# Four transformer layers in one kernel: products ahead of scores, an earlier projection for plain wide slots, context and modulation spread over slots, and transposes in two row tiles

## The diff under test

Six edits, in one diff.

1. PE's loop has `apply_probs` and `apply_probs8` ahead of `scores`, and DVE's has `divide` ahead of `take_top`.
2. `lead` is 2 for all items, so plain wide quads are projected two slots ahead; their norms move with them.
3. `turn` issues 16 transposes instead of 8: each block's rows 0 to 63 into one bank and rows 64 to 127 into the other, by turns, and signals once at the end. ACT's two exponent instructions read a bank each and write 8 pieces of 64 columns.
4. The 22 blocks of the modulation are projected in three parts of 6, 8 and 8 blocks in slots 1, 5 and 9.
5. The context's statistics come in slots 9, 13, 17 and 23, its scaling on POOL in slots 12, 16, 20 and 26, its transposes in slots 13, 17, 21 and 27.
6. `mask_k` signals after each of its four masks, and the scores of a quad wait for theirs.

```diff
 def lead(i):
 
-    return 1 if is_wide(i) and not is_rope(i) else 2
+    return 2
...
-CTX_NORM_AT = {16 + p: p for p in range(PAIRS)}
-MOD_SLOT = 3
-MOD_CUT = 1
+CTX_STATS_AT = {9: 0, 13: 1, 17: 2, 23: 3}
+CTX_SCALE_AT = {12: 0, 16: 1, 20: 2, 26: 3}
+CTX_NORM_AT = {13: 0, 17: 1, 21: 2, 27: 3}
+
+MOD_PARTS = [(0, 1), (1, 4), (4, 8), (8, SUBS)]
+MOD_AT = {1: 1, 5: 2, 9: 3}
...
                 for v in range(QUADS):
-                    last = nc.gpsimd.tensor_scalar(k_masked[e % 2][:, v, :], k8[e % 2][:], small_part("head_mask")[:, v:v + 1],
-                                                   zero[:], ALU.mult, ALU.add)
-                last.then_inc(k_masked_ready, 1)
+                    nc.gpsimd.tensor_scalar(k_masked[e % 2][:, v, :], k8[e % 2][:], small_part("head_mask")[:, v:v + 1],
+                                            zero[:], ALU.mult, ALU.add).then_inc(k_masked_ready, 1)
...
                 k, i = QUAD_NO[n], QUAD[n][0]
+                act.wait_ge(turned_ready, k + 1)
+                if k >= 2:
+
+                    act.wait_ge(heads_ready, k - 1)
                 for half in range(2):
-                    act.wait_ge(turned_ready, 2 * k + half + 1)
-                    if half == 0 and k >= 2:
-
-                        act.wait_ge(heads_ready, k - 1)
-                    nc.scalar.activation(probsT[k % 2][:, 4 * half:4 * half + 4, :],
-                                         ring(("turned", n, half)).rearrange("p (j n) -> p j n", n=P), ACT.Exp,
+                    nc.scalar.activation(probsT[k % 2][:, :, HALF * half:HALF * half + HALF],
+                                         ring(("turned", n, half)).rearrange("p (j n) -> p j n", n=HALF), ACT.Exp,
                                          scale=float(HEAD[layer_of(i)]) ** -0.5).then_inc(probs_ready, 1)
...
-                if n in QUAD:
-                    take_top(n)
                 if n - 2 in WIDE_NO:
                     divide(n - 2)
                 if n in QUAD:
+                    take_top(n)
                     shift(n)
...
                 pe.wait_ge(shifted_ready, k + 1)
-                for half in range(2):
-                    dst = await_place(("turned", n, half))
-                    for j in range(4):
-                        last = nc.tensor.transpose(dst[:, j * P:(j + 1) * P], shifted[k % 2][:, 4 * half + j, :], ident)
-                    last.then_inc(turned_ready, 1)
+
+                dst = [await_place(("turned", n, half)) for half in range(2)]
+                for j in range(8):
+                    for half in range(2):
+                        rows = slice(HALF * half, HALF * half + HALF)
+                        last = nc.tensor.transpose(dst[half][:, j * HALF:(j + 1) * HALF], shifted[k % 2][rows, j, :],
+                                                   ident[rows, rows])
+                last.then_inc(turned_ready, 1)
...
             for n in range(START, END):
-                if n in QUAD:
-                    scores(n)
                 if n - 2 in WIDE_NO:
                     apply_probs(n - 2)
                 if n - 2 in NARROW_NO:
                     apply_probs8(n - 2)
+                if n in QUAD:
+                    scores(n)
                 if n - 1 in QUAD:
                     turn(n - 1)
```

38 lines of the change are left out of this document (19 added, 19 removed).

## The computation

```python
h = _ln(x, ln1_w, ln1_b) * (1 + sc1[:, None, :]) + sh1[:, None, :]
qkv = h @ Wqkv + bqkv
q, k, v = jnp.split(qkv, 3, axis=-1)
x = x + _attn(q, k, v) @ Wos + bos
h = _ln(x, ln2_w, ln2_b) * (1 + sc2[:, None, :]) + sh2[:, None, :]
x = x + _attn(h @ Wq + bq, context @ Wk + bk, context @ Wv + bv) @ Woc + boc
h = _ln(x, ln3_w, ln3_b) * (1 + sc3[:, None, :]) + sh3[:, None, :]
x = x + jax.nn.gelu(h @ W1 + b1, approximate=False) @ W2 + b2
```

## The kernel as it stood

| | before |
|---|---|
| median of three runs | 840.43 us (835.09 to 845.48) |
| the profiled execution | 841.96 us |
| its span, first to last instruction | 840.2 us |
| PE busy | 770.5 us, 92% |
| DVE busy | 495.5 us, 59% |
| ACT busy | 428.3 us, 51% |
| POOL busy | 341.7 us, 41% |
| mean granted PE clock | 0.986 |

### One profiled run, no edit

The page is one execution under the profiler, slowest core; times in us unless marked ns, Lnnn a source line. Parts: engine busy times, 40 slices in busy tenths (PEclk is TensorE's granted clock), DMA queues, the critical chain, the costliest instruction groups (busy, mean ns, idle before and its releaser), DMA issues.

```text
span 840.2 us, 21925 instructions
## 1 busy us (share of the span) xinstructions
PE 770.5 (92%) x9000; PEld 634.5 (76%) x9000; DVE 495.5 (59%) x874; ACT 428.3 (51%) x828; POOL 341.7 (41%) x565
## 2 busy tenths in 40 slices
PE   4987898899999999999999999999999998888885
PEld 3876677687877887887887877877887877766764
DVE  4589586655656665665544445344434456888771
ACT  2365456556445444547456435444455455555653
POOL 4245523779778777867320200110102213342321
PEclk9899899999999999999999999999999999999999
DMA  8500000000000020000020000000000000000000
GB/s 322 224 4 2 2 2 2 1 2 2 2 2 2 3 102 2 2 2 2 2 101 1 2 2 2 1 2 2 2 1 2 1 2 2 2 2 2 2 14 13
DMA packets 5665, 17.57 MB, mean 21 GB/s; under 512 B 1472, under 2 KB 3776, under 8 KB 4800
## 3 DMA queue, kind: packets, MB, share of 16 engines
q1 hardware_dynamic: 5568, 16.18, 5.3%
HBM read 15.65 MB, written 0.52 MB: 19 GB/s over the span
## 4 chain that ended last, share of the span: by engine, by line
PE 57%; DVE 26%; POOL 6%; issue 6%; ACT 5%; DMA 0%; ACTq 0%; SPq 0%; POOLq 0%; DVEq 0%
DVE top L812 12%; PE ps L1153 8%; PE ps L1096 7%; PE ps L1132 6%; PE ps L1097 6%; DVE shifted L821 5%; DVE o L833 5%; PE ps L955 4%; PE ps L1009 4%; PE ps L1032 3%; PE ps L973 3%; PE ps L964 3%; PE ps L1045 3%; PE ps L1116 2%; PE ps L999 2%
## 5 line engine op out<-in xcount | busy, mean ns | idle before, releaser
L629 ACT ACTIVATE probsT<-ps 128x512 f32<-128x512 f32 x256 | 139.7, 595 | 214.5 <-PE ps L1009 214.3
L812 DVE TENSOR_REDUCE top<-ps 128x8 f32<-128x1024 f32 x128 | 155.8, 1217 | 139.7 <-PE ps L973 77.6
L821 DVE TENSOR_TENSOR shifted<-ps,top 128x1024 f32<-128x1024 f32 x128 | 156.0, 1218 | 2.2
L1009 PE MATMUL ps<-small_sb,shifted 128*128 128x128 f32 x1024 | 145.5, 287 | 0.0
L514 POOL TENSOR_TENSOR var_eps<-mean_var,epsilon 128x2 f32<-128x2 f32 x48 | 9.4, 195 | 297.8 <-DVE mean_var L771 296.7
L1009 PEld LDWEIGHTS ps<-small_sb,shifted 128*128 128x128 f32 x1024 | 114.5, 145 | 18.2 <-issue 13.8
L569 POOL TENSOR_TENSOR qk<-unrotated,small_sb 128x512 f32<-128x512 f32 x64 | 80.5, 1278 | 47.4 <-ACT unrotated L702 47.4
L886 DVE TENSOR_TENSOR xs<-ps,xs 128x256 f32<-128x256 f32 x48 | 20.3, 423 | 113.1 <-PE ps L1153 95.6
L584 POOL TENSOR_SCALAR unrotated<-k,small_sb,zero 128x256 f32<-128x256 f32 x64 | 34.6, 555 | 122.4 <-ACT k L719 122.4
L1096 PE MATMUL ps<-hT,wide_w 128*128 128x256 f32 x256 | 80.1, 394 | 4.2 <-DVE o L833 1.2
L575 POOL TENSOR_TENSOR qk<-by_cos,qk 128x512 f32<-128x512 f32 x64 | 79.9, 1270 | 0.0
(11 more groups left out here) (108 smaller groups left out, 1279.2 us busy)
## 6 DMA issues: line engine op xcount, KB each, us to landing
wide_w<-weights_dram SPq DMA_DIRECT2D x4, 2048.0 KB, 8.0
w_sb<-weights_dram SPq DMA_DIRECT2D x3, 512.0 KB, 11.8
wide_w<-mod_w_dram SPq DMA_DIRECT2D x1, 1408.0 KB, 10.7
small_sb<-small_dram SPq DMA_DIRECT2D x1, 1233.5 KB, 7.7
w_sb<-weights_dram SPq DMA_DIRECT2D x4, 256.0 KB, 11.1
w_sb<-weights_dram SPq DMA_DIRECT2D x1, 768.0 KB, 13.2
xs<-x_dram SPq DMA_DIRECT2D x4, 128.0 KB, 3.4
out_dram<-xs SPq DMA_DIRECT2D x4, 128.0 KB, 1.8
```

The costliest lines, as they stand in the source:

```text
L629: nc.scalar.activation(probsT[k % 2][:, 4 * half:4 * half + 4, :], ring(("turned", n, half)).rearrange("p (j n) -> p j n", n=P), ACT.Exp, ...
L812: nc.vector.tensor_reduce(top[k % 2][:].rearrange("p (h b) -> p h b", b=NB), score_blocks(), AX.X, ALU.max).then_inc(top_ready, 1)
L821: nc.vector.tensor_tensor(shifted[k % 2][:].rearrange("p (h b) m -> p h b m", b=NB), score_blocks(), top[k % 2][:].rearrange("p (h b) -> p ...
L1009: last = nc.tensor.transpose(dst[:, j * P:(j + 1) * P], shifted[k % 2][:, 4 * half + j, :], ident)
```

## Expected

PE was taken to bound the wide slots, the loop of scores, maximum and subtraction the narrow ones. Terms summed to -32 us, -35 with edges: span 805, profiled execution 807, 1.5 lower for the median, so 806; range 796 to 829.

## On the chip

Faster: a run takes 4.9% less time than it did.

The changed kernel takes 799.17 us (median of four runs, 798.32 to 801.81) against 842.13 for the kernel before on the same chip: ratio 0.951, 95% interval 0.948 to 0.954. The profiled execution has a span of 796.5 us, 43.7 less than before. The forecast was 806, with a range of 796 to 829. One later execution of the kernel before took 3776.08 us for no reason that its numbers show, and is in no ratio.

The account below looks back on a forecast made before the run.

Parts of the forecast that it names:

- PE sets the wide slots, the loop the narrow ones: PE time counts fully in 64 wide slots; scores, maximum and subtraction set the narrow slots' 3.33 us.
- Transposes in row tiles, 0.62 up to the projections with the change of shape: Transposes of shifted scores: 8 overlapping pairs need 0.47 us instead of 0.87, plus 0.15 for the change of shape.
- rivals A and B: Transposes: A, row tiles don't overlap, 841 us, chance 0.09; B, each of 16 costs 0.109 us, 936 us, chance 0.03.
- The period of a rope slot, 6.25: Layer 1: next products wait for the bank freed by DVE's cosine multiplication, so 6.25 us instead of 5.72.
- Of a plain one, 5.34: Layer 2: next products wait for ACT's second copy of q and k, so 5.34 us instead of 6.14.
- Rope +1, plain -22: Wide attention items, eight of each kind: rope items +1 us in total, plain items -22 us.
- GELU's banks, +5: Four wide MLP slots: products wait for a bank that GELU frees, about +1.2 us each, +5 in all.
- Narrow slots with an output projection, -0.3 each: Narrow slots where an output projection follows: it comes about 0.3 us earlier, 12 items, -3 us.
- the edges: Edges of narrow stages where MLPs make PE the bound: 8 slots x 0.4 us, taking the sum from -32 to -35.
- Context -7, modulation -2, masks -3: Context work moved into idle PE time, -7 us; modulation spread over three slots, -2; scores starting after the first mask, -3.
- Rival C, the clock falls: Shorter transposes idle PE more and the clock drops: 861 us at most, 824 in a third of the slots; chance 0.08.
- Rival D, larger ring waits: Wide slots: ACT and DVE bunch up behind later projections, 0.3 us more wait each, 825 us; chance 0.12.

Follow-up runs that it names:

- e1: Changed kernel with eight whole-array transposes put back in place of sixteen in two row tiles: 817.25 us, ratio 0.972 to the kernel before.
- e2: Kernel before with only the sixteen transposes in two row tiles added; order, leads and places as before: 844.19 us, ratio 1.005.
- e11: Changed kernel with scores ahead of products on PE and maximum ahead of division on DVE again: 826.20 us, ratio 0.984 to the kernel before.
- e7: Changed kernel with DVE multiplying ACT's SBUF copy of q and k by the cosines, not the bank: 805.26 us, ratio 0.959 to the kernel before.
- e10: Changed kernel with the ring skipping bank 0 before q/k projections in wide slots without values, outputs or norm: 792.59 us, ratio 0.944 to the kernel before.
- e4: Changed kernel with plain wide quads projected one slot ahead of their scores instead of two: 797.64 us, ratio 0.948 to the kernel before.
- e3: Kernel before with only products ahead of scores on PE and division ahead of maximum on DVE: 823.55 us, ratio 0.978.
- e5: Changed kernel with the context's work and the modulation's blocks back in their old slots: 809.91 us, ratio 0.965 to the kernel before.

## Review

### Why the prediction came near, and what in it missed

The forecast of 806 was 7 us too high. The sum behind it was -35 us, and 35 us is what lies between executions of the two kernels at the same mean clock (0.994); most of the 7 us comes with the higher clock of the changed kernel, which the sum did not have. That it fits so well is in part luck: layers 1 and 2 gained 6 us more than their terms even without slot 33, so elsewhere the gain at equal clock was smaller than the terms. Point by point:

- **PE sets the wide slots, the loop the narrow ones**: held, with e1's and e2's periods as the proof. The narrow slots kept 3.33 in all kernels.
- **Transposes in row tiles, 0.62 up to the projections with the change of shape**: 0.64 measured in a rope slot. The row tiles overlap, so rivals A and B fall. No extra step between groups of one shape held too: plain scores to transposes is 0.99, and scores to products, which change the shape, 1.09 in e11:

```profile
518.84 1.16 PE L975 MATMUL ps<-qk 64*128 64x128 f32 x16
519.93 1.15 PE L989 MATMUL ps<-v,probsT 128*64 128x65 f32 x32
```

- **The period of a rope slot, 6.25**: 2.83 + 3.45 = 6.28. **Of a plain one, 5.34**: 2.67 + 2.72 = 5.39. Right, and e7 and e10 show that the wait is the one named. It was read as a wait for the projections' banks; that only the second half's bank mattered, and that a different bank number removes it, the prediction did not see.
- **Rope +1, plain -22**: this term missed in its count. It took 16 last slots in each layer; a norm's transposes shift the banks in some, as in e4, and slots 55 and 59 (6.02, 6.03) or 67, 87 and 91 (5.20, 5.21) wait less. Rope slots at 6.27 or 6.28 are 10, not 16. Layer 1 came out at -2.2, where the prediction's terms for it (+1, half of the +5 for GELU, -1 for the shift of one slot) make +2.5; 1.1 of that is slot 33, where the kernel before ran at the lower clock. Layer 2 came out at -22.0 where they make -19.5.
- **GELU's banks, +5**: the four slots are 0.68, 0.68, 0.56 and 0.56 longer instead of 0.53 to 0.65 shorter, 4.9 together.
- **Narrow slots with an output projection, -0.3 each**: -0.43, by another mechanism (e3 and e11). With the edges, all of which I count here, layer 3 gained 7.1 where the terms -1.4 (mask), -1.5 (half of the output projections) and -3 (edges) make 5.9. But 1.6 of the 7.1 is slot 100, at the lower clock before.
- **Context -7, modulation -2, masks -3**: 12 together for the first two, the places; 3.0 for the masks. The modulation's blocks were priced by PE's time alone, and the clock of that stretch was not in the sum.
- **Rival C, the clock falls**: the opposite. The mean went from 0.986 to 0.998 in the profiled executions. Spreading the work of layer 0 raised it (e5); that the waits of 1 us in layer 1 leave it at full level, the table by stages shows (1.00). **Rival D, larger ring waits**: not seen; the largest is the 1.01 that was in the sum.

By layers the terms were too small by 1.5 (layer 0: 13.6 against 7 + 2 + 1.6 + 1.5), 4.7, 2.5 and 1.2 us, with what the clock gave in them (1.1 in layer 1, 1.6 in layer 3, an unknown part in layer 0), and the end behind slot 127 took back 1.2, since the last MLP ran at a lower granted clock (0.93 in that stretch, 1.00 before).

### What to carry to other kernels

Before pricing a shortening, look what waits directly behind it: in e2 transposes 0.3 to 0.4 us shorter in each of 64 wide slots were worth nothing, since another engine held the next group's bank, and they became worth 17 us once the order took that wait away. Where several users go round a ring of banks, the wait depends on which bank number a user gets, so read the ring's assignment beside the order; moving it by one bank gave 11 us in the slots concerned at no cost, 6 of them left in the medians. Before letting VectorE read SBUF instead of PSUM to free a bank, see what GpSimd reads beside it. And before giving a difference of a few microseconds to an edit, compare slot by slot and look at the clock in the slots that differ.

### What was not expected of the hardware

**The clock can differ between two runs of nearly the same program at the same place.** The four executions of the changed kernel already have means of 0.991 to 0.998 and take 798.32 to 801.81 us. At the start of layer 1 PE waits 2.75 us for GpSimd's rotation. In the changed kernel (timeline of PE) the scores and transposes behind that wait run at full clock:

```profile
154.05 1.17 PE L965 MATMUL ps<-qk 32*128 32x128 f32 x32 [2.75 <-POOL qk L578]
155.16 0.71 PE L1012 MATMUL ps<-small_sb,shifted 64*128 64x64 f32 x16
```

In e10, where nothing in the program differs up to there, they take twice as long:

```profile
156.68 2.09 PE L967 MATMUL ps<-qk 32*128 32x128 f32 x32 [2.75 <-POOL qk L580]
158.70 1.12 PE L1014 MATMUL ps<-small_sb,shifted 64*128 64x64 f32 x16
```

Windows of 4 us that begin 0.68 before these scores, of the changed kernel and then of e10:

```profile
153.37:157.37 4.00, 3.32 (x56) 3.01 (x57) 2.05 (x2) 1.46 (x4) 4.00 (x4) 1.00 0.02 4
```

```profile
156.00:160.00 4.00, 3.32 (x50) 3.01 (x50) 1.17 (x1) 0.14 (x1) 4.00 (x4) 0.57 0.01 4
```

The granted clock is 1.00 in one and 0.57 in the other, near its lower level, and the slot is 1.33 us longer. What decided it no run here shows. A few microseconds between two profiles need not be the edit's.

**A second SBUF operand cost nothing where VectorE came first, and much where GpSimd did.** A 128x512 product on VectorE with both inputs in SBUF took 0.69 us when it started ahead of GpSimd's product and 1.77 when it started during one; GpSimd's took 1.72 beside it and 1.27 alone. In the mean that is 511 ns more on VectorE and 359 ns more on GpSimd (e7).
